# Graph attention on one core: the second layer norm worked tile by tile, row scales moved by a slot, four exponential buffers, and row scales widened on ScalarE

**Profiler page.** The page is one execution under the profiler, slowest core; times in us unless marked ns, Lnnn a source line. Parts: engine busy times, 40 slices in busy tenths (PEclk is TensorE's granted clock), DMA queues, the critical chain, the costliest instruction groups (busy, mean ns, idle before and its releaser), DMA issues.

```text
span 1936.8 us, 52650 instructions
## 1 busy us (share of the span) xinstructions
PE 1606.4 (83%) x16642; PEld 1318.4 (68%) x16642; DVE 1360.0 (70%) x4049; ACT 1108.6 (57%) x3281; POOL 1241.2 (64%) x1515
## 2 busy tenths in 40 slices
PE   4999999478888888888888888888888888888876
PEld 3888888466666666666666666666666666666665
DVE  5556556467777777777777777777777777777765
ACT  4555555156566656665566566656655566566654
POOL 3343343257777777777777777777777777777755
PEclk9999999789899989998999899989998999899988
DMA  5444444246665656555555565555565555565645
GB/s 180 133 139 146 137 133 135 93 91 129 127 131 125 127 124 128 125 125 125 125 128 127 124 129 125 125 125 125 127 128 124 125 125 126 124 129 126 128 84 110
DMA packets 599200, 243.96 MB, mean 126 GB/s; under 512 B 545906, under 2 KB 562290, under 8 KB 599154
## 3 DMA queue, kind: packets, MB, share of 16 engines
q1 hardware_dynamic: 599154, 243.38, 54.9%
HBM read 75.52 MB, written 33.55 MB: 56 GB/s over the span
## 4 chain that ended last, share of the span: by engine, by line
PE 48%; POOL 8%; issue 8%; ACT 7%; DVE 7%; DMA 1%; POOLq 0%; DVEq 0%; ACTq 0%; SPq 0%
PE ps_g L1172 14%; PE ps_o L1223 11%; PE ps_s L1204 6%; PE ps_g L1246 6%; PE ps_g L1190 5%; ACT prob L933 4%; PE ps_g L1159 3%; POOL prob L855 2%; DVE h L1016 2%; POOL ot L860 2%; PE ps_r L1235 2%; POOL prob L850 2%; DVE a L1047 1%; ACT k L910 1%; DVE ot_raw L1075 1%
## 5 line engine op out<-in xcount | busy, mean ns | idle before, releaser
L855 POOL TENSOR_TENSOR prob<-prob 128x512 f16<-128x512 f32 x512 | 596.6, 1168 | 209.2 <-issue 174.1
L933 ACT ACTIVATE prob<-a,least 128x256 f32<-128x256 f32 x1024 | 510.1, 502 | 262.5 <-DVE least L1047 161.7
L1047 DVE CUSTOM_DVE_ANT_0 a<-ps_s,bias 128x256 f32<-128x256 f32 x1024 | 380.2, 418 | 38.3 <-PE ps_s L1204 29.2
L1172 PE MATMUL ps_g<-h2t,attn_hi 128*128 128x256 f32 x2048 | 338.4, 288 | 11.1 <-DVE x L995 10.6
L1055 DVE TENSOR_REDUCE nonzero<-a 128x2 f32<-128x512 f32 x512 | 344.9, 679 | 0.0
L1172 PEld LDWEIGHTS ps_g<-h2t,attn_hi 128*128 128x128 f32 x2048 | 282.3, 190 | 26.2 <-DVE x L995 18.1
L1223 PE MATMUL ps_o<-pt,v 128*32 128x256 f16 x6144 | 233.3, 311 | 50.4 <-DVE ot_raw L1075 36.4
L850 POOL TENSOR_SCALAR prob<-prob 128x512 f16<-128x512 f32 x256 | 158.7, 620 | 168.6 <-ACT prob L933 142.7
L1223 PEld LDWEIGHTS ps_o<-pt,v 128*32 128x32 bf16 x6144 | 171.9, 109 | 110.4 <-issue 81.1
L1246 PE MATMUL ps_g<-attn_hi,ot 128*128 128x512 f32 x512 | 171.7, 430 | 66.1 <-POOL ot L860 61.6
L1172 PE MATMUL ps_g<-h2t,attn_lo 128*128 128x256 f32 x1024 | 205.3, 282 | 0.0
(11 more groups left out here) (110 smaller groups left out, 2760.7 us busy)
## 6 DMA issues: line engine op xcount, KB each, us to landing
x_in<-in_x SPq DMA_DIRECT2D x32, 512.0 KB, 4.3
out_t_scratch<-out_t SPq DMA_DIRECT2D x32, 512.0 KB, 3.0
h<-in_x SPq DMA_DIRECT2D x32, 512.0 KB, 5.3
out_t<-out_t_scratch SPq DMA_DIRECT2D x32, 512.0 KB, 4.3
out<-result SPq DMA_DIRECT2D x64, 256.0 KB, 2.2
adj_t_in<-in_adj_t SPq DMA_DIRECT2D x32, 256.0 KB, 3.3
adj_in<-in_adj SPq DMA_DIRECT2D x32, 256.0 KB, 5.4
pt<-prob SPq DMA_TRANSPOSE x512, 3.1
```

What stands on the lines that cost most here:

```text
L855: pool.tensor_tensor(prob16[:, h % 4, 1], prob[:, h % 2], prob16[:, h % 4, 0], ALU.subtract).then_inc(p_lo_ready, 1)
L933: op = act.activation(prob[:, h % 2, t], a[:, h % AS, t], ACT.Exp, bias=least[:, h % AS, t:t + 1], scale=-1.0, accum_out=row_sum[:, u, h / ...
L1047: op = dve.tensor_tensor_reduce(a[:, h % AS, t], ps_s[:, h % QUAD, t], bias[:, u, t], -1.0, BIG, ALU.add, ALU.min, least[:, h % AS, t:t + 1])
L1172: op = pe.matmul(ps_g[:, QK_BANK[t], w * N:(w + 1) * N], (attn_hi, attn_lo)[s][:, w * KT + k, t * P:(t + 1) * P], h2t[:, m, k], start=((s, ...
```

**Starting point.**

| | before |
|---|---|
| median of 3 runs | 1939.9 us |
| the profiled execution | 1938.62 us |
| its span | 1936.8 us |
| granted TensorE clock, mean | 0.926 |
| TensorE matmul busy | 1606.4 us (83%) |
| VectorE busy | 1360.0 us (70%) |
| GpSimd busy | 1241.2 us (64%) |
| ScalarE busy | 1108.6 us (57%) |
| DMA, mean | 126 GB/s |

**Task.**

```python
B, N, D, E, H = 32, 256, 512, 4, 16
h = relu(layernorm(x))                          # x: (32, 256, 512)
W = expert_w[argmax(h.mean(1) @ router_w + router_b)]
out = adj @ (h @ W)                             # one expert per graph
x = x + relu(batchnorm_per_expert(out))         # over all graphs of an expert
h = relu(layernorm(x))                          # the second layer norm
q, k, v = heads(h @ Wq.T), heads(h @ Wk.T), heads(h @ Wv.T)   # 16 heads of 32
a = q @ k.T * D**-0.5 + 2 * adj
a = where(any(a != 0, -1), a, -inf)
p = softmax(a); p = where(isnan(p), 0, p)
x = x + (p @ v) @ Wo.T
```

**Change tried.** The second layer norm is worked by row tile: `residual_one(t)` on VectorE now makes the residual sum, its moments and the two small terms (variance plus epsilon, minus the mean) of one tile, with the bias of the slot's heads between the two tiles; GpSimd keeps the power and the product, for one tile at a time, behind the slot's split of the exponentials; ScalarE makes both tiles of h2 (VectorE made the second one), the first late in slot 4, the second in the middle of slot 5. TensorE transposes the first half of h2 late in slot 7 and the second in the middle of slot 8, with `times_v` and the transposes of the row scales ahead of them. The row scales start a slot earlier (5 and 12, transposes in 7 and 14); VectorE makes 128 x 16 of them in place and ScalarE widens them to 128 x 512. The exponentials have four buffers in place of two. The buffer index `h % 2` of `prob` becomes `h % PROBS` in the other places that read it, and the semaphores are renamed to match; those lines are left out here.

```diff
@@ -46,6 +46,7 @@
...
+PROBS = 4
...
@@ -611,18 +612,19 @@
 EARLY, MID, LATE = 0.0, 0.25, 0.5
-AT_Y = 4 + MID
+AT_Y = (4 + EARLY, 4 + MID)
+AT_ONE = 4
 AT_QK3 = (5 + MID, 6 + MID)
-AT_NORM = (5 + LATE, 5 + LATE)
-AT_H = (7 + MID, 7 + LATE)
+AT_NORM = (4 + LATE, 5 + MID)
+AT_H = (7 + LATE, 8 + MID)
 AT_QK = {0: (8 + LATE, 9 + LATE), 1: (13 + LATE, 14 + MID), 2: (15 + MID, 16 + MID)}
 AT_V = {0: (10 + MID, 11 + MID), 1: (12 + MID, 12 + MID)}
 AT_PV = tuple(QUAD * c + QUAD - 1 for c in range(KT))
-AT_INVERSE = (6, 13)
-AT_SPREAD = (8, 15)
-AT_OT = (9, 16)
-OUT = {"qk3": (6 + EARLY, 6 + MID), "h0": (6 + MID, 7 + MID), "h1": (7 + EARLY, 7 + MID),
+AT_INVERSE = (5, 12)
+AT_SPREAD = (7, 14)
+AT_OT = (8, 16)
+OUT = {"qk3": (6 + EARLY, 6 + MID), "h0": (8 + EARLY, 8 + EARLY), "h1": (8 + MID, 8 + MID),
        "qk0": (9 + EARLY, 9 + MID), "v0": (11 + EARLY, 11 + MID), "v1": (12 + EARLY, 12 + MID),
        "qk1": (14 + EARLY, 14 + MID), "qk2": (16 + EARLY, 16 + MID)}
 FIRST_V = (-4 + MID, -3 + MID)
...
@@ -818,17 +822,14 @@
                                         ALU.mult, ALU.add)
             op.then_inc(y_ready, 1)
-        def normaliser(i, u):
-            b = 2 * i + u
-            for t in range(NT):
-                wait_past(pool, h2_ready[t], b)
-            wait_alone(pool, moments_ready, b + 1)
-            pool.tensor_scalar(ln_tmp[:, 0], moments[:, :, 1], LN_EPS, 1.0, ALU.add, ALU.mult)
-            pool.tensor_scalar(ln_tmp[:, 1], moments[:, :, 0], -1.0, 1.0, ALU.mult, ALU.mult).then_inc(pool_step, 1)
-            pool.wait_ge(pool_step, 2 * b + 1)
-            pool.tensor_tensor(ln_scale[:], ln_tmp[:, 0], neg_half[:], ALU.pow).then_inc(pool_step, 1)
-            pool.wait_ge(pool_step, 2 * b + 2)
-            pool.tensor_tensor(ln_shift[:], ln_tmp[:, 1], ln_scale[:], ALU.mult).then_inc(ln_ready, 1)
+        def normaliser(i, u, t):
+            b = 2 * i + u
+            n = NT * b + t
+            wait_past(pool, h2_ready[t], b)
+            wait_alone(pool, ln_tmp_ready, n + 1)
+            pool.tensor_tensor(ln_scale[:, t:t + 1], ln_tmp[:, 0, t:t + 1], neg_half[:, t:t + 1], ALU.pow).then_inc(ln_scale_ready, 1)
+            pool.wait_ge(ln_scale_ready, n + 1)
+            pool.tensor_tensor(ln_shift[:, t:t + 1], ln_tmp[:, 1, t:t + 1], ln_scale[:, t:t + 1], ALU.mult).then_inc(ln_ready, 1)
...
@@ -863,7 +864,8 @@
         apply_bn(0, 0)
         double_adj(0, 0)
-        normaliser(0, 0)
+        for t in range(NT):
+            normaliser(0, 0, t)
         apply_bn(0, 1)
         double_adj(0, 1)
@@ -871,8 +873,6 @@
             ni, nu = nxt(i, u)
             if s - 1 + MID in FIRST_V:
                 split_v(i, u, FIRST_V.index(s - 1 + MID))
-            if s == AT_Y - MID + 1 and not last:
-                normaliser(ni, nu)
             if not last:
                 for t in range(NT):
                     if s == AT_V[t][1] - MID + 1:
@@ -880,25 +880,27 @@
             for half in range(2):
                 if s == AT_OT[half] + 1:
                     ot_low(i, u, half)
+            if head := head_at(i, u, s + LEAD, last):
+                split_prob(*head)
+            if s == AT_ONE and not last:
+                for t in range(NT):
+                    normaliser(ni, nu, t)
             if s == AT_BIAS and not last_pair:
                 pool.wait_ge(biased_ready, H * (2 * i + u + 1))
                 double_adj(i + 1, u)
             if s == AT_APPLY and not last_pair:
                 apply_bn(i + 1, u)
-            if head := head_at(i, u, s + LEAD, last):
-                split_prob(*head)
         run(pool, slot)
     @block.scalar
     def _(act):
-        def normalise(i, u):
+        def normalise(i, u, t):
             b = 2 * i + u
             wait_past(act, h2t_in_psum, 2 * b)
-            act.wait_ge(ln_ready, b + 1)
-            act.activation(h2[:, 0], x1[:, u, 0], ACT.Relu, bias=ln_shift[:, 0:1], scale=ln_scale[:, 0:1]
-                           ).then_inc(h2_ready[0], 1)
+            act.wait_ge(ln_ready, NT * b + t + 1)
+            act.activation(h2[:, t], x1[:, u, t], ACT.Relu, bias=ln_shift[:, t:t + 1], scale=ln_scale[:, t:t + 1]
+                           ).then_inc(h2_ready[t], 1)
...
@@ -913,6 +915,15 @@
             act.wait_ge(v_in_psum, NT * (2 * i + u) + t + 1)
             act.activation(v[:, u, t, :, 0:HD], ps_g[:, t].rearrange("p (h d) -> p h d", h=H), ACT.Copy).then_inc(v1_ready, 1)
+        def widen_scale(i, u, half):
+            n = 2 * (2 * i + u) + half
+            wait_past(act, ot_lo_ready, n - 1)
+            act.wait_ge(row_scale_ready, n + 1)
+            act.activation(ot_raw[:, half].rearrange("p (t h d) -> p (t h) d", t=NT, h=HH),
+                           row_inv[:, half].rearrange("p t h -> p (t h)").unsqueeze(2).to_broadcast([P, NT * HH, HD]),
+                           ACT.Copy).then_inc(scale_wide, 1)
         def copy_scale(i, u, half):
             n = 2 * (2 * i + u) + half
             act.wait_ge(scale_in_psum, n + 1)
@@ -927,10 +938,10 @@
         def softmax_exp(i, u, h):
             g = H * (2 * i + u) + h
-            wait_past(act, p_lo_ready, g - 1)
+            wait_past(act, p_lo_ready, g - PROBS + 1)
             act.wait_ge(biased_ready, g + 1)
             for t in range(NT):
-                op = act.activation(prob[:, h % 2, t], a[:, h % AS, t], ACT.Exp, bias=least[:, h % AS, t:t + 1], scale=-1.0,
+                op = act.activation(prob[:, h % PROBS, t], a[:, h % AS, t], ACT.Exp, bias=least[:, h % AS, t:t + 1], scale=-1.0,
                                     accum_out=row_sum[:, u, h // HH, t, h % HH:h % HH + 1])
             op.then_inc(exp_ready, 1)
...
@@ -952,8 +964,8 @@
             for t in FIRST_QK:
                 if at == FIRST_QK[t]:
                     qk_high(i, u, t)
-            if at == AT_NORM[0] and not last:
-                normalise(ni, nu)
+            if at in AT_NORM and not last:
+                normalise(ni, nu, AT_NORM.index(at))
...
@@ -969,6 +981,9 @@
                     v_high(ni, nu, t)
         def slot(i, u, s, last, last_pair):
+            for half in range(2):
+                if s == AT_SPREAD[half] + 1:
+                    copy_scale(i, u, half)
             pieces(i, u, s + EARLY, last)
             if head := head_at(i, u, s + LEAD, last):
                 softmax_exp(*head)
@@ -976,8 +991,8 @@
                     prob_high(*head)
             pieces(i, u, s + MID, last)
             for half in range(2):
-                if s == AT_SPREAD[half] + 1:
-                    copy_scale(i, u, half)
+                if s == AT_INVERSE[half] + 1:
+                    widen_scale(i, u, half)
                 if s == AT_OT[half]:
                     ot_high(i, u, half)
             pieces(i, u, s + LATE, last)
...
-        def residual_one(i, u):
-            b = 2 * i + u
-            dve.wait_ge(landed[u], 32 * (i + 1))
-            for t in range(NT):
-                dve.wait_ge(y_in_psum, NT * b + t + 1)
-                dve.scalar_tensor_tensor(out=x1[:, u, t], in0=ps_g[:, t], scalar=0.0, in1=x_in[:, t],
-                                         op0=ALU.max, op1=ALU.add).then_inc(x1_ready, 1)
-        def row_moments(i, u):
-            b = 2 * i + u
-            wait_past(dve, moments_ready, b)
-            wait_past(dve, ln_ready, b)
-            dve.wait_ge(x1_ready, NT * (b + 1))
-            for t in range(NT):
-                op = dve.bn_stats(partials[:, t], x1[:, u, t])
-            op.then_inc(partials_ready, 1)
-            wait_alone(dve, partials_ready, b + 1)
-            for t in range(NT):
-                op = dve.bn_aggr(moments[:, t], partials[:, t])
-            op.then_inc(moments_ready, 1)
-        def normalise(i, u):
-            b = 2 * i + u
-            wait_past(dve, h2t_in_psum, 2 * b)
-            dve.wait_ge(ln_ready, b + 1)
-            dve.tensor_scalar(h2[:, 1], x1[:, u, 1], ln_scale[:, 1:2], ln_shift[:, 1:2], ALU.mult, ALU.add
-                              ).then_inc(h2_ready[1], 1)
+        def residual_one(i, u, t):
+            b = 2 * i + u
+            n = NT * b + t
+            if t == 0:
+                dve.wait_ge(landed[u], 32 * (i + 1))
+            dve.wait_ge(y_in_psum, n + 1)
+            dve.scalar_tensor_tensor(out=x1[:, u, t], in0=ps_g[:, t], scalar=0.0, in1=x_in[:, t],
+                                     op0=ALU.max, op1=ALU.add).then_inc(x1_ready, 1)
+            dve.wait_ge(x1_ready, n + 1)
+            dve.bn_stats(partials[:, t], x1[:, u, t]).then_inc(partials_ready, 1)
+            wait_alone(dve, partials_ready, n + 1)
+            dve.bn_aggr(moments[:, t], partials[:, t]).then_inc(moments_ready, 1)
+            wait_past(dve, ln_ready, n - 1)
+            wait_alone(dve, moments_ready, n + 1)
+            dve.tensor_scalar(ln_tmp[:, 0, t:t + 1], moments[:, t, 1:2], LN_EPS, None, ALU.add)
+            dve.tensor_scalar(ln_tmp[:, 1, t:t + 1], moments[:, t, 0:1], -1.0, None, ALU.mult).then_inc(ln_tmp_ready, 1)
...
```

(67 more changed lines are left out.)

**Predicted.** TensorE's program order was taken to bound phase two. A projection 2 us later, less the 1.3 us wait removed, gave 0.7 us a graph, some 22 us over 31 graphs: 1962 us, range 1900 to 1995.

**After the run.** The edit cost 11.0% of the run time.

The changed kernel takes a median of 2152.89 us over 4 runs (2150.5 to 2154.81), the kernel before 1939.41 us in the same comparison: a ratio of 1.1099, 95% interval 1.108 to 1.1118. It is 11% slower, 213 us or 6.7 us for each of the 32 graphs, and lies outside the range. The spans of the profiled executions are 2151.7 and 1936.8 us. The time is all in phase two: up to 420 us TensorE is busy for 362.6 us in the new trace and 363.7 us in the old one. One execution of a later experiment's kernel (median 1988.31 us) took 3514.16 us and is left out of its ratio.

A forecast was written before the change was run, and what follows sets the result against it.

The forecast's parts named there:

- The 1.3 us wait for the scaled product: TensorE in phase two, each graph: should go, as row scales are copied out at slot start and multiplied a slot earlier.
- The 2.0 us wait for the low part of the attention output: TensorE, each graph: stays, since it hangs on slot 16's q and k copies and GpSimd's order, neither of which moves.
- The h2 transposes were to start 3 to 4 us later: TensorE, each graph: needs ScalarE's widened scales ahead of the h2 transposes, so these start some 3 to 4 us later.
- TensorE to get 2 us of that back: TensorE, each graph: about 2 us of the later start regained, since times_v and the scale transposes fill the gap.
- the first projection to be some 2 us later: Phase two, each graph: first projection 1 to 3 us later, put at 2, with the scales' copy out before h2's high half.
- the net term: Phase two, each graph: 2 us of later projection less the 1.3 us wait, 0.7 us slower.
- The faster side: Filled gap keeps clock up, projection not late; 1.3 us wait and over 1 us slow clock go: about 1880 us; faster 0.35.

**Why the prediction had the direction and not the size.**

The forecast was 1962 us, slower by 22; measured was 2152.89, slower by 213. It followed the right chain, from ScalarE's list over the row scales and h2 to the first projection, but its terms were too small or missing.

**The main cause.** The change brings the rows of the second layer norm (h2) and y, from which they are made, to TensorE later, and TensorE works through its list in order. With the whole row scales' part undone, the layer norm part, the new order on GpSimd and the four buffers took 2080.49 us against 1938.82 us of the kernel before: 142 us of the 213. The row scales' part, a gain of 19 us alone (1920.14 us, ratio 0.9908), costs 72 us on top of it. In the changed kernel nearly all of this shows under one name: TensorE stops in each graph in front of the transposes of the row scales, 284.6 us over the run, 6.7 us and 2.4 us in one graph, since ScalarE widens them behind both tiles of h2 and the exponentials of two heads. Most of that wait is not the price of the scales. Only moving the scales' slots back took the wait for them from 9.0 to 0.3 us a graph and the time to 2076.61 us, 2.4 us a graph less, since TensorE then stood 4.3 us for h2. Taking only the widening off ScalarE gave 2067.57 us, with 3.0 us of wait for the scales and 3.1 us for h2 and its low parts.

**What stands behind the 142 us.** Three edits share it; each was measured by undoing it, with the row scales' part undone throughout.

- GpSimd's split of the exponentials ahead of the batch norm's application: undoing it gave 2042.96 us, 38 us less. With four buffers and this order as the only change the kernel took 1964.95 us, 28 us more than before. y reaches TensorE later: its wait for y falls from 2.2 to 0.4 us a graph when the order is undone.
- ScalarE making both tiles of h2, the first ahead of head 9's exponentials and the second behind them: with the old order on GpSimd, giving the second tile back to VectorE and the first to its old place gave 1988.31 us, 55 us less, and h2's transposes began 9.9 us behind those of y in place of 11.2. These edits were undone together; the share of each is not told apart.
- The h2 transposes later, half of them behind the scores: with the old order on GpSimd, moving them back gave 2006.65 us, 36 us less.

The last two were taken from the same kernel one at a time, and what they give together was not tried; the three differences add up to 129 us, but nothing shows that they simply add. Nor were four other edits tried alone, which every kernel with the new layer norm has: the moments made by tile, the bias of head 9 a slot later on VectorE, the transposes of y on both sides of the scores, and GpSimd's power behind the split. The last of them shows in the trace of the changed kernel: the first tile's small terms wait from 1239.99 to 1244.04 us for GpSimd, and ScalarE stands 2.87 us for the shift. What it costs is not shown. From 500 to 1800 us ScalarE waits 287.9 us for VectorE's bias, 12.0 us a graph, where it waited 128.4 us, 4.8 us a graph, before; how much of that is the later bias of head 9 is open.

**Point by point.**

- The 1.3 us wait for the scaled product was to go: right. In the changed kernel it no longer appears, and with the row scales' part alone neither.
- The 2.0 us wait for the low part of the attention output was not to move: right in the main, 1.8 us.
- The h2 transposes were to start 3 to 4 us later, TensorE to get 2 us of that back, and the first projection to be some 2 us later. These last 2 us are met by luck, out of two misses that cancel. Behind the start of the transposes of y, those of h2 began 9.0 us later before (1132.15 to 1141.15) and 14.0 us later after (1237.19 to 1251.17), 5.0 us more. From there to the start of the first projection it took 6.3 us before (to 1147.46) and 3.35 us after (to 1254.52), so 3.0 us were got back. The projection's start moved by 2.0 us.
- Missed: the projection itself takes longer, 5.2 us in place of 3.1 (1254.52 to 1259.70, against 1147.46 to 1150.56), so its end moved by 4.1 us. The second half of h2 is now transposed right ahead of it, and TensorE stands 1.5 us for that half's low part (the lines below). Some 0.3 us more is the lower clock: the first six matmuls took 1.27 us against 0.96. Over 26 graphs after and 29 before, the three shifts are 5.1, 2.0 and 4.1 us.

```profile
1254.52 1.03 PE L1170 MATMUL ps_g<-h2t,attn_hi 128*128 128x256 f32 x4
...
1257.30 0.74 PE L1170 MATMUL ps_g<-h2t,attn_hi 128*128 128x256 f32 x4 [1.52 <-DVE h2t L1024]
```

- Missed: the second half's scales. The forecast asked only about the first. VectorE widened them two slots ahead of their transposes; ScalarE widens them one slot ahead, behind that slot's exponentials, and TensorE waits another 2.4 us there.
- Missed: GpSimd's order. The forecast gave the split's move no term. It delays y, a wait of 34.9 us in 26 graphs, 1.3 us each.
- Sum: 4.1 for the end of the projection, 2.4 and 1.3 for the two misses, less 1.3, is 6.5 us a graph, against 6.7 measured. The step that failed is the net term, 0.7 us a graph: the lateness of the projection was put at 2 us and was 4.1 by its end, and two waits of 2.4 and 1.3 us were put at nothing.
- The faster side that the forecast named, 1.3 us of wait and over 1 us of slow clock gone in each graph, comes to 71 us over 31 graphs, 1869 us at most, and not about 1880. It did not come: the clock fell as before and at two more places.

During the 6.68 us that TensorE idles the granted clock falls, and it is at 0.50, 1.2 GHz, from 1250.2 to 1254.5. The Trainium skill's page "TensorE: Matmul & The Clock Gate", section "What's actually happening", has the array at half rate after idling and at the full one after being busy. The trace agrees, with 0.50 granted behind the gap.

The four buffers gave nothing that can be seen here: ScalarE's exponentials no longer wait for GpSimd (89.5 us before from 500 to 1800 us), but their wait for VectorE's bias grew from 128.4 to 287.9 us in the same stretch. What the buffers are worth alone was not tried.

A rule that bears on all of this is in the Trainium skill's page "PSUM — Partial Sum Buffer", section "Engine vs sequencer instructions": matmuls start and finish in program order, and the queues of the other engines are strict first in, first out. The traces agree: TensorE began the scale transposes at 1250.29 while h2, which the next ones read, was complete 2.2 us earlier (1248.12), and ScalarE began the widening at 1249.53 while the scales were complete at 1245.93.

**What to carry to other kernels.**

When work moves to an engine with idle time, count what stands ahead of it in that engine's list at that point, not its busy share: ScalarE was 57% busy, and a copy of 0.62 us still began 3.6 us after what it reads was complete. The name on the longest wait is not its price: taking away 8.7 us of wait for the scales gave back 2.4 us a graph, since h2, next in TensorE's order, was late too. Follow every consumer that moved ahead by a slot, the second one of a pair too, and every producer that moved behind another piece, even when its buffers were made deeper. Two changes that share an engine are to be timed apart and together: here a gain of 1% alone became a loss on top of the other.

**What the hardware showed that was not expected.**

Part of the loss is in TensorE's busy time. The same 16642 matmuls took 47 us more, and the mean granted clock is 0.897 in place of 0.926. Not only the long gap has work at the lower clock behind it: the granted clock was 0.50 behind a wait of 2.4 us (1217.8 to 1221.1) and 0.52 from 1231.5 to 1234.9, behind one of 1.8 us. What stands behind a gap pays: the transposes of the row scales took 389 ns each in place of 286. The p @ v matmuls (`times_v`) went the other way, 279 ns in place of 311, since they now run ahead of the gap.
